# A third decay buffer, in SBUF, for the first mixer phase of a vision tower

## What was changed

A third decay buffer is laid over `w_tok`, the SBUF tile of the token projection's weight, which is not read once the phase's units run. The states use the three buffers in turn across unit borders, and ScalarE makes each decay three states ahead instead of two. `THREE_FROM = 0` makes this hold from the first state.

```diff
+THREE_FROM = 0
...
+        side = w_tok[:, :, :].rearrange("p k d -> p (k d)")
+        DECAYS = UNITS * STATES
+
+        def decay_home(at):
+            if at < THREE_FROM:
+                return dec[at % 2][:, 0:FLAT]
+            return (dec[0], dec[1], side)[(at - THREE_FROM) % 3][:, 0:FLAT]
+
+        def decay_next(at):
+            if at < THREE_FROM - 2:
+                return at + 2
+            return THREE_FROM + at % 2 if at < THREE_FROM else at + 3
+
+        def decay_made(at):
+            return at + (3 if at + 2 >= THREE_FROM + 1 else 2)
...
 # ScalarE, decay(x, n)
-                d = seqs(dec[n % 2][:, 0:FLAT])
+                d = seqs(decay_home(x * STATES + n))
...
 # ScalarE, front
-                    decay(f, 0)
-                    decay(f, 1)
+                    for n in range(decay_made(-1) + 1):
+                        decay(f, n)
...
 # ScalarE, main, step s
-                        if s + 2 < STATES:
-                            decay(x, s + 2)
-                        elif front is not None:
-                            decay(front, s + 2 - STATES)
+                        for at in range(decay_made(x * STATES + s - 1) + 1, decay_made(x * STATES + s) + 1):
+                            if at < DECAYS:
+                                decay(at // STATES, at % STATES)
...
 # VectorE
-            def clear(n):
-                v_.memset(seqs(dec[n % 2][:, 0:FLAT])[:, :, 0:1], 0.0).then_inc(s_free, 1)
+            def clear(at):
+                v_.memset(seqs(decay_home(at))[:, :, 0:1], 0.0).then_inc(s_free, 1)
...
 # scan, times_ratio and c_product alike
-                d = dec[n % 2][:, 0:FLAT]
+                d = decay_home(x * STATES + n)
...
 # VectorE, main, step s
-                        if x + 1 < UNITS or s + 2 < STATES:
+                        at = x * STATES + s
+                        if decay_next(at) < DECAYS:
...
-                            clear(s)
+                            clear(decay_next(at))
+                        if at == THREE_FROM - 1:
+                            clear(THREE_FROM + 2)
```

More of the change, by code:

```diff
@@ L1624, in c_product @@
                 dve.wait_ge(s_rh, x * STATES + n + 1)
-                h = dec[n % 2][:, 0:FLAT].rearrange("p (j t) -> p j t", j=J)
+                h = decay_home(x * STATES + n).rearrange("p (j t) -> p j t", j=J)
                 v_.tensor_tensor(val[n % VALS][:, :, :], h, row(n, 1), ALU.mult).then_inc(s_cdir, 1)
@@ L1656, in front @@
                     dve.wait_ge(s_tokh, CHUNKS * 3)
-                    clear(0)
-                    clear(1)
+                    for n in range(3 if THREE_FROM == 0 else 2):
+                        clear(n)
                     f_suffix(f)
```

## The program it belongs to

```python
delta = jax.nn.softplus(delta @ W_dt + b_dt)
dA = jnp.einsum('bld,dn->bldn', delta, A)
dB_u = jnp.einsum('bld,bld,bln->bldn', delta, xi, B)
dA_shift = jnp.pad(dA[:, 1:], ((0, 0), (0, 1), (0, 0), (0, 0)))
dA_cumsum = jnp.exp(jnp.flip(jnp.cumsum(jnp.flip(dA_shift, 1), axis=1), 1))
x_ss = jnp.cumsum(dB_u * dA_cumsum, axis=1) / (dA_cumsum + 1e-12)
y = jnp.einsum('bldn,bln->bld', x_ss, C) + xi * Dp
return y * jax.nn.swish(res) @ W_out
```

## Baseline

| | before |
|---|---|
| median of 3 runs | 2168.56 us |
| the profiled execution's own time | 2168.39 us |
| span of its trace | 2166.5 us |
| VectorE busy, 111 to 711 us (most of the first mixer phase) | 485.47 us of 600 |
| GpSimd busy in the same stretch | 467.18 us |
| ScalarE busy in the same stretch | 470.33 us |
| TensorE matmuls busy in the same stretch | 426.10 us, mean granted clock 0.82 |
| one product with the ratio on VectorE, from PSUM | 1.08 to 1.09 us |
| one product with C on VectorE, from PSUM | 1.08 us |

### Its profile

One profiled execution on the slowest core, in us unless ns is written; L12 is line 12 of the kernel. 1 busy time (PEld: TensorE's weight loads), 2 busy tenths in 40 slices (PEclk: granted clock), 3 DMA queues, 4 the chain that ended last, 5 costly groups with the idle time before them and its releaser, 6 DMA issues. The chain is left out here.

```text
span 2166.5 us, 22293 instructions
## 1 busy us (share of the span) xinstructions
PE 1752.0 (81%) x6448; PEld 1116.4 (52%) x6449; DVE 1524.1 (70%) x1482; ACT 1154.1 (53%) x2475; POOL 1396.7 (64%) x726
## 2 busy tenths in 40 slices
PE   6787667677666569999996788988888888888876
PEld 4454344344333366777774555555555555555533
DVE  1178877778879552323332599999999999998994
ACT  0378786786786301111111466666666666666640
POOL 0178777777778202222220499999999999998980
PEclk9878888788788759999998799999999999999995
DMA  3311211211211292000013322222222222222201
GB/s 131 123 56 36 90 57 52 81 57 54 79 57 38 52 248 72 24 25 24 25 24 93 118 91 91 91 91 90 90 90 90 73 84 89 83 89 90 91 34 34
DMA packets 48627, 163.02 MB, mean 75 GB/s; under 512 B 7309, under 2 KB 16664, under 8 KB 48568
## 3 DMA queue, kind: packets, MB, share of 16 engines
q1 hardware_dynamic: 44344, 153.66, 21.3%
q0 software_dynamic: 4224, 8.66, 1.4%
HBM read 151.60 MB, written 10.69 MB: 75 GB/s over the span
## 5 line engine op out<-in xcount | busy, mean ns | idle before, releaser
L421 POOL TENSOR_TENSOR c_val<-c_dx,c_rows 128x888 f32<-128x888 f32 x256 | 538.8, 2132 | 3.3 <-POOL c_dx L409 2.2
L500 PE MATMUL c_ps_y<-c_val,ident 128*128 128x444 f32 x1024 | 423.7, 560 | 22.3 <-DVE c_val L848 19.9
L843 DVE TENSOR_TENSOR_SCAN c_dec<-c_dec,c_val 128x888 f32<-128x888 f32 x192 | 385.0, 2005 | 57.5 <-ACT c_dec L744 49.6
L1614 DVE TENSOR_TENSOR_SCAN a_dec<-a_dec,a_val 128x888 f32<-128x888 f32 x128 | 257.5, 2011 | 79.6 <-ACT a_dec L1465 69.6
L500 PEld LDWEIGHTS c_ps_y<-c_val,ident 128*128 128x128 f32 x1024 | 198.8, 198 | 205.3 <-issue 161.0
L1207 PE MATMUL a_ps_y<-a_val,a_half_id 128*128 128x444 f32 x512 | 246.8, 628 | 49.4 <-DVE a_val L1626 43.1
L1144 POOL TENSOR_TENSOR a_val<-a_dx,a_rows 128x888 f32<-128x888 f32 x128 | 275.2, 2160 | 18.0 <-PE a_ps_y L1207 17.2
L1149 POOL TENSOR_TENSOR a_val<-a_val,a_rows 128x888 f32<-128x888 f32 x80 | 165.3, 2066 | 116.2 <-DVE a_val L1621 115.3
L1465 ACT ACTIVATE a_dec<-a_delta,a_m_a 128x288 f32<-128x288 f32 x384 | 172.1, 491 | 126.3 <-DVE a_dec L1544 125.7
L426 POOL TENSOR_TENSOR c_val<-c_val,c_rows 128x888 f32<-128x888 f32 x64 | 182.9, 2858 | 63.0 <-DVE c_val L843 61.0
L1477 ACT ACTIVATE a_ratio<-a_suffix,a_shift,a_half_a 128x296 f32<-128x296 f32 x384 | 213.0, 621 | 0.0
(11 more groups left out here) (266 smaller groups left out, 2940.3 us busy)
## 6 DMA issues: line engine op xcount, KB each, us to landing
c_rows<-rows SPq DMA_DIRECT2D x128, 592.0 KB, 5.0
a_rows<-rows SPq DMA_DIRECT2D x64, 592.0 KB, 4.0
a_ratio<-in_x SPq DMA_DIRECT2D x8, 864.0 KB, 4.5
b_w_gate<-in_w_gate SPq DMA_DIRECT2D x8, 576.0 KB, 11.2
b_w_up<-in_w_up SPq DMA_DIRECT2D x8, 576.0 KB, 12.6
b_w_down<-in_w_down SPq DMA_DIRECT2D x8, 576.0 KB, 12.3
c_rows<-y_rows SPq DMA_DIRECT2D x4, 768.0 KB, 8.9
z_scratch<-a_behind_z SPq DMA_DIRECT2D x8, 222.0 KB, 4.3
```

Of the source, the lines that this page charges most:

```text
L421: g.tensor_tensor(val[n % VALS][:, :, :], dx[x.buf][:, :, :], row(n, 0), ALU.mult).then_inc(s_val, 1)
L500: m = mm(ps_y[:, h, 0:YB], ident[:, :], v[:, h * YB:(h + 1) * YB], start=lead, stop=last)
L843: v_.tensor_tensor_scan(out, d, v, 0.0, ALU.mult, ALU.add).then_inc(s_scan, 1)
L1614: v_.tensor_tensor_scan(d, d, flat(val[n % VALS][:, :, :]), 0.0, ALU.mult, ALU.add).then_inc(s_scan, 1)
```

## A guess before measuring

The prediction took VectorE to bound the first mixer phase. Exclusion with GpSimd adds 103 us, less 50 us credited for earlier decays, gives +53 us with other phases unchanged: 2222 us, range 2184 to 2260.

## On the chip

New time over old: 1.0272, so slower.

| | before | after |
|---|---|---|
| median, times of before and after alternated on one chip | 2168.4 us (4 runs) | 2226.48 us (4 runs, 2225.35 to 2228.46) |
| the profiled execution's span | 2166.5 us | 2225.7 us |
| first scan to last gate product of the first mixer | 111.37 to 731.70 us, 620.3 us | 110.22 to 790.89 us, 680.7 us |
| VectorE busy and idle from 111 us to the end of that phase | 501.68 of 624 us, idle 122.3 | 630.55 of 684 us, idle 53.5 |

The ratio is 1.0272 (95% interval 1.0259 to 1.0285): the change makes the kernel slower by 2.7%, about 59 us. The two traces differ by 59.2 us, and the last gate product of the first mixer (`a_work`) starts 59.2 us later, so all of the difference is inside that phase. The table's last line splits the two stretches, which differ by 60.0 us: VectorE is busy 128.9 us longer and idle 68.9 us less.

What follows compares the result with a forecast made beforehand.

Steps and rivals of the forecast that it cites:

- VectorE bounds the phase, and waits for decays.: First mixer phase, about 600 us: it waits on VectorE, which sat idle 69.6 us for decays ScalarE had not made.
- Scan, ratio product and C product all pay, not the scan alone.: First mixer: all three operations of every third state, 43 of 128, take two SBUF inputs and exclude GpSimd.
- The rival: First mixer: only the scan pays, 43 x 0.70 = 30 us against 50 us gained, 2149 us; chance of faster 0.10.
- The size of the cost.: First mixer, SBUF-decay states: scan waits 1 us, ratio about 1.5, C product sometimes; 2.4 in all, 43 x 2.4 = 103 us.
- Making decays three states ahead should take most of that away; I credit 50 us.: First mixer: of VectorE's 69.6 us idle for decays, waits over 4 us shrink to one or two, gaining 50 us.
- 470 us of GpSimd plus 150 us of exclusive VectorE work exceed the phase's 600 us.: First mixer: GpSimd's 470 us and newly exclusive VectorE work of 150 us make 620 us, above 600 before any misfit.

## Looking back

### Why the prediction was right, and where a step of it missed

The forecast was slower, 2222 us; 2226.48 us was measured. The main cause of the loss is that in this kernel VectorE and GpSimd exclude each other when VectorE takes two operands from SBUF and GpSimd reads SBUF. With the third decay buffer in SBUF, a third of the states' scans and products became such operations, and they took 131.9 us longer than the same operations with the decay in PSUM (a scan 3.26 us against 2.01 us). When GpSimd's two products were replaced by fills, which only write, the changed kernel took 2134.28 us and its SBUF scans 2.02 us, while the kernel before with the same fills took 2151.5 us. The change, a loss of 58 us with GpSimd's real products, was a gain of 17 us without their reads.

- **VectorE bounds the phase, and waits for decays.** Right, though before the change the bound was not sharp: from 111 to 735 us VectorE was busy 502 us, ScalarE 481 and GpSimd 474. But ScalarE's idle time was mostly waits for VectorE's clears (117 us of it from 120 to 720 us), and with GpSimd's busy time cut from 467 to 207 us of 600 by the fills the time fell by only 0.7%. After the change VectorE was busy 631 of 684 us.
- **Scan, ratio product and C product all pay, not the scan alone.** Right, and in the sum this decides the sign. The rival, that only the scan pays 0.70 us as in the second mixer, would have given 2149 us. In the second mixer the scan is the only operation on an SBUF decay; here the scans account for 52.2 us of the 131.9 us and the products for the other 79.7 us.
- **The size of the cost.** Too small. It was put at 1 us for the scan and 1.5 us for the ratio product, with the C product "sometimes" on top, yet at 2.4 us in all, less than the first two terms alone; over 43 states that made 103 us. Measured were 131.9 us in 42 states of the trace, 3.14 us each: 1.24 us for the scan, 1.45 us for the ratio product (60.9 us in 42), and 0.45 us for C products, which paid 1.45 us in each of 13 states (the prediction counted 16).
- **"Making decays three states ahead should take most of that away; I credit 50 us."** This step missed, though its number fits. VectorE's waits for ScalarE did fall, by 52.5 us (69.6 to 17.1), and none over 4 us was left of ten. But with the third buffer kept and decays made two ahead, as before the change, they were 22.8 us: 46.8 us of the fall came without the lead. Most of that comes from a VectorE that is slower in a third of its states and leaves ScalarE time to catch up: with fills, which leave VectorE fast, the same kernel waited 57.4 us for decays. A smaller part is the buffer's own: the kernel before with fills waited 75.7 us. The lead itself is worth about 9 us with GpSimd's real products and 12 to 14 us with fills in place of products. With fills the whole change gained only 17 us: ratios, made two ahead, now came late (33.6 us of waits), and making those three ahead too took the waits for ratios away but brought those for decays from 15.9 back to 37.8 us.
- **470 us of GpSimd plus 150 us of exclusive VectorE work exceed the phase's 600 us.** This argument was loose: 600 us was the stretch looked at, and from the first scan to the last gate product the phase took 620.3 us before. The sum of 620 us only reached that. The phase took 680.7 us after; that the two engines also wait for each other's data would explain the rest, but no run separates it.

That the total came out within 5 us is in part luck, as two errors offset each other: the cost was 29 us larger than put, and where 50 us were credited 68.9 us of VectorE's idle time vanished, 52.5 us of it waits for ScalarE and 8.9 us the one wait for a GpSimd product.

The Trainium skill, in "SBUF — State Buffer", section "Who interferes with whom", says that a VectorE instruction with two SBUF inputs contends with a GpSimd instruction that reads SBUF, and not with one that only writes it. The runs agree on both halves: 3.26 us for a scan beside products, 2.01 us for one that ran beside two fills.

### What to carry to other kernels

By these runs, a buffer moved from PSUM to SBUF is nearly free for VectorE only as long as none of its operations then has two SBUF operands beside a GpSimd that reads. Count every operation that touches the buffer. Here each paid 1.2 to 1.7 us, half to one GpSimd instruction (2.1 us), with GpSimd busy 467 of 600 us before the change. A wait that disappears is not yet a gain: if the waiting engine was made slower, the wait may have gone for that reason, and one run with the new buffer and the old lead shows what the lead itself gives. And more lead for one of two streams that the same engine makes (here decays and ratios) moves much of the wait to the other stream.

### What the runs showed of the hardware

The engine whose record starts first does not always go first. In two of the eight units a scan from SBUF took 8.2 us. One of them, in the timeline of the kernel after, 326 to 345 us:

```profile
329.68 2.07 POOL L1161 TENSOR_TENSOR a_val<-a_dx,a_rows 128x888 f32<-128x888 f32 x1
...
330.82 8.22 DVE L1630 TENSOR_TENSOR_SCAN a_w_tok<-a_w_tok,a_val 128x888 f32<-128x888 f32 x1
...
331.71 2.06 POOL L1166 TENSOR_TENSOR a_val<-a_val,a_rows 128x888 f32<-128x888 f32 x1
...
333.72 1.44 POOL L1171 TENSOR_TENSOR a_behind_z<-a_behind_z,a_rstds 96x592 f32<-96x592 f32 x1
...
335.11 2.06 POOL L1161 TENSOR_TENSOR a_val<-a_dx,a_rows 128x888 f32<-128x888 f32 x1
337.12 3.60 POOL L1148 TENSOR_TENSOR a_delta<-a_delta,a_lnx 128x888 f32<-128x888 f32 x1
```

Three GpSimd operations that start after the scan run at their usual length, each starting as the last ends, and only the fourth waits (3.60 us against 1.91 us in the kernel before). The scan stood behind four GpSimd operations before its own 2 us. At 373.02 us the like scan stood behind one only. The Trainium skill, in "SBUF — State Buffer", section "Who interferes with whom", says: "Issue order, not op shape, decides who blocks." By the start times in this trace that did not hold here. Why GpSimd went first three more times in these two places is open.
